# An attention and mixture-of-experts layer: weights by chunk, loads on other queues, a clearing in pieces

## The chip, the core and the metric

The kernel runs on one core of a Trainium2 chip. The metric is the device time of one execution in microseconds (us), as the median of several runs. The engines that matter here are TensorE (PE in the profile: matmul), VectorE (DVE), ScalarE (ACT), GpSimd (POOL) and SyncE (SP), which here only issues transfers. Transfers run on 16 DMA engines, fed by the queues of SyncE, ScalarE and GpSimd.

## The reference

A block of a transformer on 8 batches of 256 tokens of width 256, in float32, with modulation by a condition `c`:

```python
mod = (_silu(L0_c) @ L0_wmod).reshape(L0_c.shape[0], 6, 1, -1)
sa, ca, ga, sb, cb, gb = (mod[:, 0], mod[:, 1], mod[:, 2], mod[:, 3], mod[:, 4], mod[:, 5])
...
h = _layernorm(x, axis=-1) * (1 + ca) + sa
x = x + ga * _L0_attn_ref(h, ...)      # 32 heads, 8 key/value heads, window 128, a sink per head
h = _layernorm(x, axis=-1) * (1 + cb) + sb
x = x + gb * _L0_ffn_ref(h, ...)       # all 2048 tokens as one list
```

The second part routes each token to 6 of 64 experts, in 4 of 8 groups of experts, with room for 48 rows per expert over all tokens, in their order; what finds no room is dropped. Each expert computes `silu(rows @ w_gate) * (rows @ w_up) @ w_down` with an inner width of 96, and the weighted results go back to their tokens. A shared expert of the same width is added for all tokens.

## The kernel before

The program is three blocks, one after the other: setup, attention and experts. In each block every engine has its own list of instructions, ordered by semaphores; at the end of a block all five engines meet, and the next begins when the last has come.

**Setup.** SyncE loads the inputs and constants, ScalarE's queue the twelve pieces of the projection weights. TensorE computes the modulation, VectorE the statistics of the norms, and ScalarE, GpSimd and VectorE split the projection weights in two parts. At its end SyncE issues loads that are needed later, and then clears two tables in device memory from a tile of zeros: the rows that go to the experts (`xbuf`, 3,264 KB, L280) and the rows that come out of them (`ybuf`, 12,288 KB in one transfer, L282). The semaphore `zero_out` counts both; GpSimd waits for both before its first scatter into `xbuf`.

**Attention.** 66 rounds `n`, one for each batch `b` and key head `l` with an offset of two: `b, l = divmod(n - 2, 8)`. A round computes the scores of one group of heads, the softmax, the values of the round before and the output projection of the one before that. The routing and the shared expert of batch `b - 1` are spread over the rounds of batch `b`. In each, GpSimd scatters the rows of tokens with an indirect transfer into `xbuf` (L665), in the rounds l = 6 and 7. SyncE's queue holds the loads of modulation rows: `load_a` and `load_gate` (L586, L589), and `load_b` (L592), which waits until the shared expert of an earlier batch has been read.

After the last round each engine has an `end()`. VectorE does the last batch's routing, GpSimd first the products of the shared expert (`shared_act`, L660 and L662), which wait for VectorE's reciprocal of the gate (L1004), and then the last batch's scatters, as many as are needed; when all have landed it sets `rows_written`. SyncE's `end()` loads the experts' weights: a chunk is four experts, and 13 of 16 chunks have a slot. The first four slots lie where the projection weights were and may be filled once the last projection is done (`proj_done`); the other nine lie where attention's tiles were, and wait for the last product with `wo` (`op_done`, L1392). Each chunk is three transfers of 384 KB (L1533 twice, L1539). In these, the runs that are contiguous in device memory have 768 bytes (one expert's row pair of `w_gate` or `w_up`) or 1,024 bytes (a row of `w_down`). Behind all 39 stand, in the same queue, the wait for `rows_written`, four loads of the first chunks' rows (L1544) and two of metadata in runs of 64 bytes (L627).

**Experts.** Per chunk TensorE turns the rows (L1629), multiplies by gate and up (L1645), turns the hidden (L1659) and multiplies by down (L1671); ScalarE and VectorE work between, and GpSimd scatters the results into `ybuf` (L1838). SyncE, in a loop over the chunks `a`, loads the rows of chunk a + 4 when chunk a's have been turned, and then, as long as there are any, the weights of chunk a + 13 when chunk a is done. In the end the results are gathered by token (L1617), weighted and added.

## Time and profile before

| | us |
|---|---|
| median of 3 runs | 1029.32 |
| lowest and highest | 1026.76, 1029.41 |
| the profiled execution | 1033.57 |
| its span, first to last instruction | 1031.8 |
| busy: TensorE / VectorE / ScalarE / GpSimd | 820.5 / 756.3 / 575.4 / 419.1 |
| begin of the attention block, by GpSimd's first instruction | 56.87 |
| begin of the experts block, by TensorE's first instruction | 902.75 |

The profile shows one execution. Busy times are shares over stages with different limits, so a stage is read from its own stretch. A transfer has two times there: the issue, which keeps the issuing engine (shown as SPq, ACTq or POOL), and the landing. An issue can be long where the queue has not yet taken up the transfer before it.

### The profile page before, as it was taken

How to read it: one execution, taken by the hardware profiler on the slowest of the kernel's cores; microseconds unless marked ns; L12 is line 12 of the kernel's file. 1: busy time of each engine (PE TensorE's matmuls, PEld its weight loads, DVE VectorE, ACT ScalarE, POOL GpSimd, SP SyncE). 2: the span in 40 equal slices, each digit the busy share in tenths (PEclk: the TensorE clock that was granted, in tenths of full speed). 3: DMA queues.
4: the chain of work that ended last, by engine and by line, in shares of the span. 5: the costliest groups of instructions: out<-in, count | busy, mean ns of one | idle time of the engine just before them, and what ended most of it. 6: DMA issues, size and time to landing. Idle time of an engine off the chain costs nothing. (4 is left out here: it accounts for less than half of the span.)

```text
span 1031.8 us, 21946 instructions
## 1 busy us (share of the span) xinstructions
PE 820.5 (80%) x8135; PEld 656.7 (64%) x8135; DVE 756.3 (73%) x2031; ACT 575.4 (56%) x1777; POOL 419.1 (41%) x370
## 2 busy tenths in 40 slices
PE   3037999998999899988989998999899861078566
PEld 0036888786877778777768786877777740056354
DVE  3526777788889889889887888889788856056345
ACT  1215867775677567757765675687566720024422
POOL 1233332444734475266436544734374152015500
PEclk9569999999999999999999999999999985579889
DMA  9497000000100000000000000000000099965285
GB/s 301 137 371 241 1 13 1 23 12 7 49 21 12 7 27 2 12 5 25 12 1 6 22 12 3 4 21 2 3 24 2 2 203 234 212 168 143 68 326 219
DMA packets 69977, 76.16 MB, mean 74 GB/s; under 512 B 10771, under 2 KB 64299, under 8 KB 69872
## 3 DMA queue, kind: packets, MB, share of 16 engines
q1 hardware_dynamic: 58624, 65.43, 21.7%
q10 hardware_dynamic: 5440, 5.24, 1.5%
q0 software_dynamic: 5808, 4.09, 1.4%
q8 instruction: 66, 1.08, 0.4%
q14 instruction: 39, 0.32, 0.1%
HBM read 52.59 MB, written 34.66 MB: 85 GB/s over the span
## 5 line engine op out<-in xcount | busy, mean ns | idle before, releaser
L787 ACT ACTIVATE probs<-sc,neg_max 128x256 f32<-128x256 f32 x512 | 238.3, 500 | 32.6 <-DVE neg_max L907 32.6
L741 ACT ACTIVATE probs_t<-tb 128x512 f32<-128x512 f32 x256 | 140.0, 607 | 183.9 <-PE tb L1356 183.9
L650 POOL TENSOR_TENSOR rope_a<-rope_a,rope_b 128x512 f32<-128x512 f32 x80 | 103.6, 1295 | 290.0 <-DVE rope_b L895 289.2
L901 DVE TENSOR_REDUCE row_max<-sc 128x4 f32<-128x1024 f32 x128 | 155.3, 1213 | 32.1 <-PE sc L1344 31.8
L1356 PE MATMUL tb<-ident,probs 128*128 128x128 f32 x1024 | 137.6, 276 | 1.7 <-ACT probs_t L741 0.9
L1370 PE MATMUL tb<-probs_t,v 128*64 128x256 f32 x1024 | 128.0, 393 | 0.0
L1392 PE MATMUL op<-wo,heads_t 128*128 128x256 f32 x512 | 121.2, 380 | 0.8 <-DVE heads_t L930 0.8
L1356 PEld LDWEIGHTS tb<-ident,probs 128*128 128x128 f32 x1024 | 112.2, 141 | 12.5 <-issue 3.9
L787 ACT ACTIVATION_READ_ACCUMULATOR probs<-sc,neg_max 128x1 f32 x512 | 119.3, 233 | 0.0
L1344 PE MATMUL sc<-k_t,q_t 32*128 32x256 f32 x3072 | 110.7, 289 | 0.0
L1344 PEld LDWEIGHTS sc<-k_t,q_t 32*128 32x128 f32 x3072 | 97.7, 188 | 13.9 <-issue 13.9
L200 POOL TENSOR_TENSOR q_t<-rope_a,q_t 128x512 fp32r<-128x512 f32 x64 | 82.2, 1285 | 58.2 <-ACT q_t L763 58.1
L1319 PE MATMUL pj<-ht_hi,w_hi 128*128 128x256 f32 x320 | 98.5, 308 | 9.1 <-DVE rope_b L895 7.5
L1392 PEld LDWEIGHTS op<-wo,heads_t 128*128 128x128 f32 x512 | 92.3, 190 | 11.1 <-DVE heads_t L930 1.2
L665 POOL DMA_INDIRECT expert_rows_in<-h,scatter_index x89 | 88.8, 998 | 23.3 <-issue 23.2
L1370 PEld LDWEIGHTS tb<-probs_t,v 128*64 128x64 f32 x1024 | 69.7, 139 | 40.5 <-issue 12.9
L1319 PE MATMUL pj<-ht_lo,w_hi 128*128 128x256 f32 x320 | 91.6, 286 | 0.0
L1319 PE MATMUL pj<-ht_hi,w_lo 128*128 128x256 f32 x320 | 91.4, 286 | 0.0
L895 DVE SCALAR_TENSOR_TENSOR rope_a<-pj,bias,cos 128x256 f32<-128x256 f32 x160 | 76.2, 476 | 14.7 <-PE pj L1319 14.7
L895 DVE SCALAR_TENSOR_TENSOR rope_b<-pj,bias,sin 128x256 f32<-128x256 f32 x160 | 75.8, 474 | 0.0
L1319 PEld LDWEIGHTS pj<-ht_hi,w_hi 128*128 128x128 f32 x320 | 61.9, 193 | 13.4 <-issue 11.3
L930 DVE TENSOR_TENSOR heads_t<-tb,sums_t 128x512 f32<-128x512 f32 x64 | 43.9, 685 | 32.2 <-PE tb L1370 16.6
(198 smaller groups left out, 1477.6 us busy)
## 6 DMA issues: line engine op xcount, KB each, us to landing
expert_rows_out<-zero SPq DMA_DIRECT2D x1, 12288.0 KB, 50.1
gathered<-expert_rows_out SPq DMA_DIRECT2D x8, 1536.0 KB, 9.2
w_gate_up<-in_w_gate SPq DMA_DIRECT2D x16, 384.0 KB, 7.1
w_gate_up<-in_w_up SPq DMA_DIRECT2D x16, 384.0 KB, 10.9
w_down<-in_w_down SPq DMA_DIRECT2D x16, 384.0 KB, 10.9
expert_rows_in<-zero SPq DMA_DIRECT2D x1, 3264.0 KB, 17.4
w_raw<-in_wqkv ACTq DMA_DIRECT2D x12, 256.0 KB, 11.7
mod_b<-modulation SPq DMA_DIRECT2D x8, 384.0 KB, 3.7
```

The source lines that it names most:

```text
L200: return dve_or_pool.tensor_tensor(lo, full, hi.bitcast(F32), ALU.subtract)
L650: nc.gpsimd.tensor_tensor(rope_a[:, job.par], rope_a[:, job.par], rope_b[:, job.par], ALU.add).then_inc(roped, 1)
L665: nc.gpsimd.indirect_dma_start(xbuf, bass.IndirectOffsetOnAxis(ap=scatter_index[:, i, j:j + 1], axis=0), h2[:, b % 2, i], None, bounds_che ...
L741: nc.scalar.activation(dst, tb[bank][:, :], ACT.Copy).then_inc(drained[bank], 1)
L787: nc.scalar.activation(probs[:, par, i, h], sc[:, h, i], ACT.Exp, bias=neg_max[:, par, h, i:i + 1], accum_out=row_sum[:, par, h, i:i + 1]) ...
L895: nc.vector.scalar_tensor_tensor(out, pj[:, e * S:(e + 1) * S], k["bias"][:, job.u, e:e + 1], table, ALU.add, ALU.mult).then_inc(pj_read, 1)
L901: nc.vector.tensor_reduce(row_max[:, par, heads], sc[:, heads], AX.X, ALU.max).then_inc(row_max_done, 1)
L1319: last = nc.tensor.matmul(pj[:, e * S:(e + 1) * S], lhs, rhs, start=(j == 0), stop=(j == len(terms) - 1))
L1344: last = nc.tensor.matmul(sc[:, h, i], q_t[at, par, qp, e, i * P:(i + 1) * P], k_t[at, g, kp, e], start=False, stop=(e == 1 and qp == 1), ...
L1356: last = nc.tensor.transpose(tb[bank][:, j * S + i * P:j * S + (i + 1) * P], probs[:, par, i, h, j * P:(j + 1) * P], ident[:])
L1370: last = nc.tensor.matmul(out[c * D:(c + 1) * D, m], v[:, g, j, h * D:(h + 1) * D], probs_t[:, h, j], start=(j == 0 and m == 0), stop=(j = ...
L1392: last = nc.tensor.matmul(op[:, i], heads_t[:, m, i * P:(i + 1) * P], k["wo"][:, s * 2 + m], start=(s == 0 and i == 0 and m == 0), stop=(s ...
```

## The change

- The clearing of `ybuf` is taken out of setup. SyncE issues it in eight pieces in the rounds l = 2 and l = 6 of batches 0 to 3, each behind the scores of its round. GpSimd's first scatter waits for the clearing of `xbuf` alone, and all nine are waited for before `rows_written`.
- `load_b` goes from SyncE's queue to ScalarE's, at the end of the round l = 6 of its own batch.
- The weights come in two arrays laid out by chunk in device memory, `w_gate_up` and `w_down`. A chunk is two transfers (768 and 384 KB), each one contiguous piece of device memory, in runs of 6,144 and 4,096 bytes for a partition, under one semaphore.
- In SyncE's `end()` only the weights are left. The wait for `rows_written`, the four loads of rows and the two of metadata go to the end of ScalarE's `end()`.
- In the last batch, `shared_act` goes from GpSimd to VectorE.

The diff, cut to its core:

```diff
 def setup(...):
             sp.dma_start(xbuf.rearrange("(p n) m -> p n m", p=P),
                          k["zero"][:].unsqueeze(1).to_broadcast((P, SLOTS // P, ROW))).then_inc(late["zero_out"], 16)
-            sp.dma_start(ybuf.rearrange("(p n) m -> p n m", p=P),
-                         k["zero"][:, 0:M].unsqueeze(1).to_broadcast((P, B * S * K // P, M))).then_inc(late["zero_out"], 16)
 def attention(...), SyncE:
-            def load_b(b):
-                sp.dma_start(mod_b[:], mod_dram[bass.ds(b, 1), 3:6].to_broadcast((P, 3, M))).then_inc(mod_b_in, 16)
+            def clear_outputs(piece):
+                sp.dma_start(ybuf.rearrange("(q p n) m -> q p n m", q=PIECES, p=P)[piece],
+                             k["zero"][:, 0:M].unsqueeze(1).to_broadcast((P, B * S * K // P // PIECES, M))).then_inc(late["zero_out"], 16)
             def step(n, b, l):
+                if 0 <= b < PIECES // 2 and l in (2, 6):
+                    sp.wait_ge(scores_done, n + 1)
+                    clear_outputs(2 * b + l // 4)
...
                     load_gate(b)
-                    if b > 1:
-                        await_read(sp, ffn_unit(b - 2, "SD"))
-                    if b > 0:
-                        load_b(b - 1)
             def end():
-                await_read(sp, ffn_unit(B - 2, "SD"))
-                load_b(B - 1)
                 sp.wait_ge(proj_done, units[NG_ALL - 3, "first"].pj + 1)
                 for a in range(w["first"]):
-                    load_gate_up(sp, t, w, a)
-                    load_down(sp, t, w, a)
+                    load_weights(sp, t, w, a)
                 sp.wait_ge(op_done, NG_ALL)
                 for a in range(w["first"], w["held"]):
-                    load_gate_up(sp, t, w, a)
-                    load_down(sp, t, w, a)
-                sp.wait_ge(meta_cleared, 1)
-                sp.wait_ge(rows_written, 1)
-                for a in range(ROWS):
-                    load_rows(sp, early, xbuf, a)
-                for q in range(2):
-                    sp.dma_start(early["meta"][q * PAIR_ROWS:q * PAIR_ROWS + CAP],
...
+                    load_weights(sp, t, w, a)
 GpSimd:
                 if b == 0:
-                    pool.wait_ge(late["zero_out"], 32)
+                    pool.wait_ge(late["zero_out"], 16)
             def end():
-                shared_act(B - 1)
...
+                pool.wait_ge(late["zero_out"], 16 * (1 + PIECES))
                 pool.wait_ge(scattered, 16 * (NT * K * fb + counts[0] + counts[1]))
 ScalarE:
+            def load_b(b):
+                act.dma_start(mod_b[:], mod_dram[b:b + 1, 3:6].to_broadcast((P, 3, M))).then_inc(mod_b_in, 16)
             def step(n, b, l):
...
+                if b >= 0 and l == 6:
+                    if b > 0:
+                        await_read(act, ffn_unit(b - 1, "SD"))
+                    load_b(b)
             def end():
...
                 unit_out(units["end", "HST"], hs_t[:], S, F)
+                act.wait_ge(meta_cleared, 1)
+                act.wait_ge(rows_written, 1)
+                for a in range(ROWS):
+                    load_rows(act, early, xbuf, a)
+                for q in range(2):
+                    act.dma_start(early["meta"][q * PAIR_ROWS:q * PAIR_ROWS + CAP],
...
 VectorE, end():
                 sigmoid_gate(fb)
+                shared_act(dve, fb)
 the loads of weights:
-    for u, name in enumerate(("w_gate", "w_up")):
-        sp.dma_start(w["gate_up"][r][:, u], t[name].rearrange("e (p k) f -> p e (k f)", k=KM)[:, e])\
-            .then_inc(w["gate_up_in"][r], 16)
+def load_weights(sp, t, w, a):
+    r = a % w["held"]
+    sp.dma_start(w["gate_up"][r][:], t["w_gate_up"][a]).then_inc(w["weights_in"][r], 16)
+    sp.dma_start(w["down"][r][:], t["w_down"][a]).then_inc(w["weights_in"][r], 16)
 kernel(), the arrays:
+        "w_gate_up": np.stack([a["L0_ffn_w_gate"], a["L0_ffn_w_up"]]).reshape(2, NCHUNK, CHUNK, P, KM * F).transpose(1, 3, 0, 2, 4),
+        "w_down": a["L0_ffn_w_down"].reshape(NCHUNK, CHUNK, F, M).transpose(0, 2, 1, 3),
```

The first place is SyncE's queue around the end of setup, before. `expert_rows_in` is `xbuf`, `expert_rows_out` is `ybuf`; the branch that waits for a barrier is the begin of the attention block.

```order
L278 DMA token<-in_token 128x16
L280 DMA expert_rows_in<-zero 3072x1x272 [waits zeroed]
L282 DMA expert_rows_out<-zero 12288x1x256
L213 UNCONDITIONAL_BRANCH [waits const_in]
L583 UNCONDITIONAL_BRANCH [waits barrier_Pool_Activation_PE_DVE_SP_release]
L586 DMA mod_a<-modulation 128x512 [waits h_ready]
L589 DMA gate_a<-modulation 128x256
```

The same place of the changed kernel:

```order
L279 DMA token<-in_token 128x16
L281 DMA expert_rows_in<-zero 3072x1x272 [waits zeroed]
L214 UNCONDITIONAL_BRANCH [waits const_in]
L590 UNCONDITIONAL_BRANCH [waits barrier_Pool_Activation_PE_DVE_SP_release]
L593 DMA mod_a<-modulation 128x512 [waits h_ready]
L596 DMA gate_a<-modulation 128x256
L599 DMA expert_rows_out<-zero 1536x1x256 [waits scores_done] x2
```

The clearing of `ybuf` stands now behind the loads for the next batch, as two pieces of an eighth each.

The second place is SyncE's queue around the end of attention, before: the last weights, then the rows.

```order
L1533 DMA w_gate_up_296<-in_w_up 128x4x192
L1539 DMA w_down_297<-in_w_down 96x4x256
L1544 DMA rows<-expert_rows_in 96x2x256 [waits rows_written,meta_cleared]
L1544 DMA rows<-expert_rows_in 96x2x256 x3
L627 DMA meta<-expert_rows_in 48x32x16 x2
L404 UNCONDITIONAL_BRANCH
L1596 UNCONDITIONAL_BRANCH [waits barrier_Pool_Activation_PE_DVE_SP_release]
```

And in the changed kernel ScalarE's list at the same place:

```order
L759 ACTIVATE pos<-tb 128x128 [waits index_done,filled1]
L728 ACTIVATE hs_t<-pj 96x256 [waits proj_done]
L1534 DMA rows<-expert_rows_in 96x2x256 [waits rows_written,meta_cleared]
L1534 DMA rows<-expert_rows_in 96x2x256 x3
L863 DMA meta<-expert_rows_in 48x32x16 x2
L403 UNCONDITIONAL_BRANCH
L1691 UNCONDITIONAL_BRANCH [waits barrier_Pool_Activation_PE_DVE_SP_release]
```

The loads of rows and metadata stand behind ScalarE's last copy instead of behind SyncE's weights.

The third place is GpSimd's list where the last batch's scatters begin, before; `hs` are the products of the shared expert:

```order
L660 TENSOR_TENSOR hs<-sg,rs 128x192 [waits pj_read,sg_step]
L662 TENSOR_TENSOR hs<-hs,rs 128x192 [waits hs_step]
L665 DMA expert_rows_in<-h,scatter_index 3072x272 [waits index_done]
L665 DMA expert_rows_in<-h,scatter_index 3072x272
L726 TENSOR_LOAD n_scatters [waits scatters_counted]
```

In the changed kernel:

```order
L649 DMA expert_rows_in<-h,scatter_index 3072x272 [waits index_done]
L649 DMA expert_rows_in<-h,scatter_index 3072x272 x2
L649 DMA expert_rows_in<-h,scatter_index 3072x272 [waits index_done]
L649 DMA expert_rows_in<-h,scatter_index 3072x272
L708 TENSOR_LOAD n_scatters [waits scatters_counted]
```

The two products are gone from ahead of the last batch's first scatter (the second wait for `index_done`).

## Rows read from the trace of the kernel before

**Rows 1.** Page, part 2: busy share of the DMA engines in 40 slices (tenths).

```profile
DMA  9497000000100000000000000000000099965285
```

**Rows 2.** Timeline at setup's end: start, us, engine, line, operation [idle before <-releaser].

```profile
37.96 3.03 DVE L200 TENSOR_TENSOR w_lo<-w_raw,w_hi 128x512 fp32r<-128x512 f32 x5
...
45.65 10.57 SPq L282 DMA_DIRECT2D expert_rows_out<-zero  x1
56.87 0.53 POOL L713 MEMSET meta<- 128x512 f32 x1 [22.13 <-POOLq L213]
```

**Rows 3.** Timeline at attention's end: SyncE's issues, and TensorE's first work behind.

```profile
827.39 0.32 SPq L592 DMA_DIRECT2D mod_b<-modulation  x1
...
889.46 1.81 SPq L1539 DMA_DIRECT2D w_down<-in_w_down  x1
891.39 3.04 SPq L1544 DMA_DIRECT2D rows<-expert_rows_in  x4
894.47 7.83 SPq L627 DMA_DIRECT2D meta<-expert_rows_in  x2
...
902.75 0.89 PE L1629 MATMUL pt<-ident,rows 96*128 96x96 f32 x4 [33.79 <-PEq L404]
```

**Rows 4.** Timelines of VectorE and GpSimd: the last batch's indices, products and scatters.

```profile
861.36 0.16 DVE L1086 COPY h<-token 128x2 f32<-128x2 f32 x1
...
864.28 0.59 POOL L660 TENSOR_TENSOR hs<-sg,rs 128x192 f32<-128x192 f32 x1 [19.98 <-DVE sg L1004]
864.95 0.69 POOL L662 TENSOR_TENSOR hs<-hs,rs 128x192 f32<-128x192 f32 x1
865.79 1.02 POOL L665 DMA_INDIRECT expert_rows_in<-h,scatter_index  x1 [0.15 <-issue]
...
871.16 0.97 POOL L665 DMA_INDIRECT expert_rows_in<-h,scatter_index  x1 [0.30 <-issue]
```

**Rows 5.** Windows: busy of PE, PEld, DVE, ACT, POOL; granted clock, DMA share, GB/s.

```profile
102.00:115.00 13.00, 13.00 (x142) 11.37 (x139) 10.46 (x26) 10.12 (x35) 2.57 (x2) 1.00 0.00 1
...
838.00:864.00 26.00, 5.66 (x19) 3.60 (x18) 18.76 (x83) 2.89 (x6) 5.08 (x5) 0.61 1.13 229
864.00:891.00 27.00, 2.74 (x6) 1.41 (x6) 6.28 (x14) 0.38 (x1) 6.40 (x7) 0.50 1.08 241
...
901.00:902.00 1.00, 0.00 (x0) 0.00 (x0) 0.00 (x0) 0.00 (x0) 0.00 (x0) 0.50 0.21 68
...
996.00:1004.00 8.00, 6.66 (x30) 5.21 (x28) 3.97 (x8) 3.62 (x12) 0.00 (x0) 1.00 0.95 365
```

**Rows 6.** Page, part 6: the scatters of rows, count and median us to landing.

```profile
expert_rows_in<-h,scatter_index POOLq DMA_INDIRECT x89, 2.3
```

**Rows 7.** By line: ScalarE's issues (ns min/median/max), and landing of L1544's loads.

```profile
L1760 ACTq DMA_DIRECT2D out<-result x8: 378/458/462, 992.2 to 1029.2; - x8
...
L300 ACTq DMA_DIRECT2D w_raw<-in_wqkv x12: 425/582/2932, 3.2 to 14.0; - x12
...
DMA to landing us min/median/max: 2.4/6.1/10.6
```

**Rows 8.** By line: last projections and last products with wo (first to last start).

```profile
L1319 PE MATMUL pj<-ht_lo,w_hi x320: 277/281/416, 64.4 to 801.8; 128*128 128x256 f32 x160
...
L1392 PE MATMUL op<-wo,heads_t x512: 379/379/483, 105.2 to 837.8; 128*128 128x256 f32 x171
```

**Rows 9.** Timeline of TensorE in the experts block.

```profile
919.73 1.47 PE L1645 MATMUL pg<-w_gate_up,rows_t 128*64 128x192 f32 x16
925.17 0.87 PE L1629 MATMUL pt<-ident,rows 96*128 96x96 f32 x4 [3.97 <-DMA rows<-expert_rows_in]
...
937.85 1.47 PE L1645 MATMUL pg<-w_gate_up,rows_t 128*64 128x192 f32 x16
...
941.04 1.47 PE L1645 MATMUL pg<-w_gate_up,rows_t 128*64 128x192 f32 x16
```

**Rows 10.** The chain that ended last, there: start, us, what.

```profile
917.72 7.41 DMA rows<-expert_rows_in
```

More of the change, by code:

```diff
@@ L77 @@
 AHEAD = 2
+PIECES = 8
 TURN_BANKS = 2
@@ L192, in build @@
             k["zero"] = sa("zero", [P, ROW])
-            setup(nc, t, k, late, xbuf, ybuf, mod_dram)
-            attention(nc, t, k, w, early, late, xbuf, mod_dram)
+            setup(nc, t, k, late, xbuf, mod_dram)
+            attention(nc, t, k, w, early, late, xbuf, ybuf, mod_dram)
         experts(nc, t, w, early, x, ident, slot_weight, xbuf, ybuf, mod_dram)
@@ L208, in wait_alone, with setup @@
     eng.wait_ge(semaphore, value)
-def setup(nc, t, k, late, xbuf, ybuf, mod_dram):
+def setup(nc, t, k, late, xbuf, mod_dram):
     with ExitStack() as c:
@@ L386, in _, with attention @@
             last.then_inc(mod_done, 1)
-def attention(nc, t, k, w, early, late, xbuf, mod_dram):
+def attention(nc, t, k, w, early, late, xbuf, ybuf, mod_dram):
     x, ident = k["x"], k["ident"]
@@ L575, in residual, with shared_act @@
             eng.tensor_tensor(xb, xb, attn[:], ALU.add).then_inc(x1_done, 1)
+        def shared_act(eng, b):
+            eng.wait_ge(sg_step, 3 * b + 3)
+            await_read(eng, ffn_unit(b, "RS"))
+            eng.tensor_tensor(hs[:], sg[:, :, E:], rs[:, :, E:E + F], ALU.mult).then_inc(hs_step, 1)
+            eng.wait_ge(hs_step, 2 * b + 1)
+            eng.tensor_tensor(hs[:], hs[:], rs[:, :, E + F:], ALU.mult).then_inc(hs_step, 1)
         def add_shared(eng, b):
@@ L692, in step @@
                 if ffn and l == 4:
-                    shared_act(b - 1)
+                    shared_act(pool, b - 1)
                 if b >= 0 and l == 2:
@@ L867, in end @@
                 unit_out(units["end", "HST"], hs_t[:], S, F)
+                act.wait_ge(meta_cleared, 1)
[4 more added lines that the diff above has]
+                    act.dma_start(early["meta"][q * PAIR_ROWS:q * PAIR_ROWS + CAP],
+                                  xbuf.rearrange("(e two s) m -> two s e m", two=2, s=CAP)[q, :, :, M:]).then_inc(early["meta_in"], 16)
             rounds(step, start, end)
@@ L1509, in expert_weights @@
 def expert_weights(nc, ctx, base, end):
-    w = dict(gate_up=[], down=[], first=0, held=0, at=base, gate_up_in=[], down_in=[])
+    w = dict(gate_up=[], down=[], first=0, held=0, at=base, weights_in=[])
     w["sem"] = lambda n: ctx.enter_context(nc.semaphore(n))
@@ L1606, in _ @@
                     sp.wait_ge(down_done, a + 1)
-                    load_gate_up(sp, t, w, a + held)
-                    load_down(sp, t, w, a + held)
+                    load_weights(sp, t, w, a + held)
             sp.wait_ge(down_done, NCHUNK)
@@ L1634, in gate_up @@
                 par, r = a % 2, a % held
-                pe.wait_ge(w["gate_up_in"][r], 32 * loads(a))
+                pe.wait_ge(w["weights_in"][r], 32 * loads(a))
                 pe.wait_ge(turned_out, a + 1)
@@ L1663, in down @@
                 par, r = a % 2, a % held
-                pe.wait_ge(w["down_in"][r], 16 * loads(a))
                 pe.wait_ge(hid_t_done, a + 1)
```

16 lines of the change are left out of this document (1 added, 15 removed).

## The prediction

> **What bounds the kernel now.** I read the 40 slices of the page first, to find the stages in which the DMA engines are busy while the others are not, then the timelines of the stage ends, then the windows for rates. The slices show two such stages: the first four digits and the stretch that begins at slice 32, about 826 us [rows 1]. The program is three blocks, and at the end of each all engines meet. So a block ends with its slowest engine, and in both stretches that is SyncE, which does nothing but issue transfers.
>
> End of setup: VectorE ends its last split at 37.96 + 3.03 = 41.0 us, GpSimd idles 22.13 us. SyncE sits in the issue of the clearing of the output rows from 45.65 for 10.57 us, and 0.65 us after that the attention block begins, at 56.87 [rows 2].
>
> End of attention: the last scatter of rows is issued at 871.16 [rows 4], the last product with wo started at 837.8 [rows 8]. SyncE issues the experts' weights right behind the load of modulation at 827.39, the last one ends at 889.46 + 1.81 = 891.27; only then come the four loads of rows (to 894.43) and two of metadata (to 902.30). TensorE had idled 33.79 us when it began at 902.75 [rows 3]. That stretch is bound by the DMA engines: from 838 to 891 their busy share is above 1 at 229 to 241 GB/s [rows 5].
>
> Between them, the attention rounds are bound by TensorE: it is busy 13.00 of 13.00 us while ScalarE is busy 10.12 [rows 5].
>
> **Term 1, the clearing leaves setup.** The 12,288 KB transfer is cut into eight of 1,536 KB and issued by SyncE in the rounds, each behind a wait on a scores semaphore. What is late next at the end of setup is SyncE's clearing of the experts' rows, issued just ahead of 45.65. VectorE ended at 41.0, so SyncE stays the last, and the attention block begins 0.65 us behind its issue at 45.6, near 46.3: **−10.6 us**, the 10.57 of the row and the step of 0.05 ahead of it [rows 2]. In the rounds the pieces lie beside TensorE's work, on DMA engines whose digits there are 0 [rows 1]; behind a piece in SyncE's queue stand only the loads of modulation rows, two rounds or more ahead of their use. I cost them at nothing. If that cover failed, the price is at most what the clearing cost before, 10.6 us.
>
> **Term 2, the end of attention.** It has a chain of its own now.
> First GpSimd. Its two products for the shared expert (864.28 on) stood ahead of the last scatters and waited for a reciprocal of VectorE; they go to VectorE's queue, behind that reciprocal. The indices were complete at 861.36 + 0.16 = 861.52. With the step of 0.15 us seen ahead of the first scatter, that starts near 861.7 instead of 865.79, 4.1 us sooner, and the last ends at 871.16 + 0.97 − 4.1 = 868.0 [rows 4]. Landing takes 2.3 us in the median [rows 6]: the rows are written by about 870.4. VectorE gains two products (0.59 and 0.69 us on GpSimd [rows 4], no more than that here) and ends near 872, which is not the last.
> Then ScalarE. It waits for the rows now, with nothing queued behind but the block's end, and issues four loads and the two of metadata. One issue on its queue takes 0.46 us [rows 7]: four take 1.8 (872.3), the first of metadata 0.5 (872.8). The second is unknown on this queue. On SyncE's the two took 7.83 us together [rows 3], behind a backlog; with the backlog gone, four windows like that of 901 to 902 (share about 0.2, so little else in flight) show the first of them still being worked off for some 4 us [rows 5]. So it lies between 0.5 and 7.3 us; I take 4, the row of an empty queue, which gives 876.8, and 0.4 for the meeting of the engines (902.30 to 902.70 before): TensorE begins at **877.2** where it began at 902.75, **−25.5 us**. The ends are 873.7 and 880.5 (−29.0 and −22.2).
> This needs SyncE to be done by then. Its wait for the shared expert of batch 6 and the load of modulation (827.39 [rows 3]) are gone from ahead of the weights, so the first four chunks may go after the last projection, whose last products start at 801.8 [rows 8], 26 us sooner. The other nine wait for the last product with wo, 837.8 + 0.4 = 838.2. A chunk is three transfers of 384 KB, 1.18 MB, so nine are 10.6 MB. Before, a transfer read runs of 768 or 1,024 bytes from four experts; now a chunk lies in one piece, 6,144 and 4,096 bytes a partition. The nearest rows for such runs are the gathers at the end, 6,144 bytes a token: 365 GB/s at a share of 0.95 [rows 5]. At that rate the nine are in 29 us later, at 867; at 235 GB/s 45 us later, at 883, with the last issued some 8 us sooner, so near 875 (an estimate: a load of rows issued behind the weights landed up to 10.6 us later, an undisturbed one after 2.4 [rows 7], so the queue runs that far ahead). Either is ahead of ScalarE's 876.8.
> The Trainium skill, "DMA: Bandwidth & Descriptors", section "Specifications", asks for transfers of 512 bytes or more for line rate. By that rule runs of 768 bytes are long enough and the layout gives nothing; the windows of 229 to 241 GB/s at a full share beside 365 speak against it. What it would make of the time is the first rival.
>
> **Term 3, the experts.** From the fifth chunk's products (919.73) to the eighth's (937.85) are 18.1 us, where three of the later steps take 3 × 3.19 (937.85 to 941.04): 8.5 us are lost, because a load of rows is queued behind a chunk of weights. The fifth to be loaded takes 7.41 us and TensorE waits 3.97 for it [rows 9, 10]; two shorter waits and matmuls at a lower granted clock make up the rest. With two issues for three and 1.18 MB at 365 instead of 235 GB/s (3.2 for 5.0 us), each such load comes 1.8 to 2.3 us sooner. Two waits give that back whole or in part and some of the low clock goes with them: **−4 us**, between 0 (the rate stays) and −8.5 (no wait left).
>
> **The rest.** ScalarE issues eight loads of modulation in the rounds, at 0.46 us: 3.7 us if all lay on the path. TensorE has no gap there and ScalarE has three idle us in 13 [rows 5]: nothing. That its issues would block behind SyncE's long ones is not seen: in setup its twelve loads went out between 3.2 and 14.0 us with a median issue of 582 ns, while SyncE was loading too [rows 7].
>
> **Sum:** −10.6 − 25.5 − 4 = −40.1 us. Against the profiled execution's own 1033.57 us that gives 993.5. The median of the runs, 1029.32, lies 4.25 lower, so the forecast for it is **989 us**.
>
> **Rivals.**
> *The layout gives nothing.* The weights stay near 235 GB/s. They and the rows then share the engines until 883; the slowest row load before took 10.6 us [rows 7], from 870.5 that is 881, and term 2 falls to −21.7; term 3 is 0. Sum −32.3: 997 us. For it: the old runs are not tiny. Against: the gathers' 365 GB/s.
> *The rows still wait for the weights.* As above, but the rows and metadata on ScalarE's queue are only served when SyncE's queue is empty, and take the 11.4 us from 891.27 to 902.70 after the last weight issue, at 875 to 883: the block ends at 890, 13 us sooner than before, and the sum is −10.6 − 12.7 = −23: 1006 us. The Trainium skill, same page, section "Issuing engines are not separate DMA queues", says that another issuing engine only saves issue time, since all run on the same 16 DMA engines. The rows agree that these were full, but show the loads of rows standing behind 39 issues on one queue, which is issue time.
> *The clearing is not hidden*, and costs the rounds the same 10.6 us: the change does not do what it says, and 1000 us is left.
> *Slower than before.* A chunk in one contiguous piece is read slower than one spread over four experts. With term 1 in hand the attention block would have to end 10.6 us later than it did, at 913: nine chunks in 75 us, 141 GB/s. Below that the kernel gets slower, at 100 GB/s (106 us for the nine) by some 31 us (1060) and more in the experts. Against it: the gathers read contiguous pieces at 365.
>
> **How the numbers follow.** The forecast with its own bounds has 0.63 (its terms' ends give 981 to 997), the layout rival 0.20, the uncovered clearing 0.06, the rows behind the weights 0.06, slower 0.03, no change at all 0.02. Down to two in ten left out, the range is 982 to 1002. About 0.3% (3 us) is what a measurement of this kernel tells from no change. Faster 0.95, same 0.02, slower 0.03.
>
> **What would show it.** Right: attention begins near 46 us; TensorE's gap ahead of the first turned rows ends near 867 (877.2 less 10.6); the windows of the weights show over 330 GB/s; the wait for rows in the fifth chunk is under 2.5 us; the round's length is unchanged. Wrong: ScalarE's issue of metadata over 8 us, SyncE's last weight issue later than ScalarE's last, TensorE idle in the rounds with pieces, or weights at 240 GB/s or less.

## The result, and the profile after

The changed kernel took **999.72 us** in the median (995.35 to 1001.13) against 1029.37 for the kernel before on the same chip: a ratio of 0.9704, 95% interval 0.9663 to 0.9744, 29.65 us less. The forecast was 989, the range 982 to 1002. The profiled executions took 1033.57 and 1001.13 us, with spans of 1031.8 and 999.0; the 32.8 us between the spans are what follows.

**The end of setup.** The changed kernel's DMA slices (page, part 2) no longer have the two full digits behind the first ones of [rows 1], and busy slices now lie in the rounds:

```profile
DMA  9340102010411111020000000000000338964285
```

The timeline at the same place as [rows 2]: SyncE's last issue is the clearing of the experts' rows, and GpSimd starts the attention block at 45.68, not 56.87, **11.2 us sooner**.

```profile
44.43 0.61 SPq L281 DMA_DIRECT2D expert_rows_in<-zero  x1
45.68 0.52 POOL L697 MEMSET meta<- 128x512 f32 x1 [10.86 <-POOLq L214]
```

The line of the eight pieces (count, ns min/median/max, then landing): each is half a microsecond of SyncE's time.

```profile
L599 SPq DMA_DIRECT2D expert_rows_out<-zero x8: 512/522/525, 111.2 to 440.9; - x8
...
DMA to landing us min/median/max: 6.2/6.6/7.4
```

**The end of attention.** Windows as in [rows 5] (busy PE, PEld, DVE, ACT, POOL; clock, DMA share, GB/s). In the round TensorE is still busy 13.00 of 13.00 us, with a piece beside it at a DMA share of 0.20. The weights move at 244 to 307 GB/s at a full share, and the engines are full until about 869.

```profile
102.00:115.00 13.00, 13.00 (x138) 11.32 (x136) 10.56 (x26) 10.33 (x35) 4.54 (x4) 1.00 0.20 69
...
828.00:840.00 12.00, 4.80 (x12) 3.24 (x12) 7.94 (x26) 1.69 (x3) 3.94 (x4) 0.66 1.02 307
840.00:850.00 10.00, 0.55 (x6) 0.29 (x5) 7.67 (x50) 1.20 (x3) 0.00 (x0) 0.50 1.02 282
...
860.00:866.00 6.00, 0.00 (x0) 0.00 (x0) 0.00 (x0) 0.00 (x0) 0.00 (x0) 0.50 1.00 244
866.00:869.00 3.00, 0.00 (x0) 0.00 (x0) 0.00 (x0) 0.00 (x0) 0.00 (x0) 0.50 1.07 219
869.00:871.00 2.00, 0.00 (x0) 0.00 (x0) 0.00 (x0) 0.00 (x0) 0.00 (x0) 0.50 0.66 84
```

The timeline that answers to [rows 3, 4]: SyncE is done with the weights at 842.9, the last scatter is issued at 856.27, but ScalarE's loads of rows wait until 864.05. TensorE begins at 873.10 and not at 902.75: 29.65 us sooner, of which the attention block did 29.65 − 11.2 = **18.45**.

```profile
840.83 2.07 SPq L1530 DMA_DIRECT2D w_down<-in_w_down  x1
...
856.27 0.97 POOL L649 DMA_INDIRECT expert_rows_in<-h,scatter_index  x1 [0.30 <-issue]
864.05 2.54 ACTq L1534 DMA_DIRECT2D rows<-expert_rows_in  x4
866.62 6.00 ACTq L863 DMA_DIRECT2D meta<-expert_rows_in  x2
873.06 0.33 SPq L1588 DMA_DIRECT2D own_slot<-in_own_slot  x1
873.10 0.89 PE L1618 MATMUL pt<-ident,rows 96*128 96x96 f32 x4 [16.22 <-PEq L403]
```

**The experts.** TensorE's timeline, as [rows 9]: the fifth chunk's products start at 890.08, the eighth's at 905.28, 15.2 us for 18.1: **2.9 us** less. The first wait for rows is 2.67 us where it was 3.97, and two of 1.34 and 1.43 follow.

```profile
890.08 1.47 PE L1634 MATMUL pg<-w_gate_up,rows_t 128*64 128x192 f32 x16
894.22 0.72 PE L1618 MATMUL pt<-ident,rows 96*128 96x96 f32 x4 [2.67 <-DMA rows<-expert_rows_in]
...
898.81 0.72 PE L1618 MATMUL pt<-ident,rows 96*128 96x96 f32 x4 [1.34 <-DMA rows<-expert_rows_in]
...
903.49 0.72 PE L1618 MATMUL pt<-ident,rows 96*128 96x96 f32 x4 [1.43 <-DMA rows<-expert_rows_in]
905.28 1.47 PE L1634 MATMUL pg<-w_gate_up,rows_t 128*64 128x192 f32 x16
```

The load behind that first wait, in the chain of waits, takes 6.59 us where [rows 10] had 7.41:

```profile
887.58 6.59 DMA rows<-expert_rows_in
```

The sum: 11.2 + 18.45 + 2.9 = 32.55 of 32.8 us. Terms 1 and 3 were priced at 10.6 and 4, term 2 at 25.5. These are distances between one profiled execution of each kernel. The one before lies 4.2 us above its kernel's median, the one after 1.4 us, so the medians differ by less, 29.65.

### The profile page after: what moved, and what is told of

It reads as the page before. It is cut to its first block and busy times, and to the rows that moved or that the text cites. A ratio compares the mean times of both kernels' runs of the same rounds, so it can differ in the third digit from the quotient of the medians.

```text
span 999.0 us, 21935 instructions
## 1 busy us (share of the span) xinstructions
PE 818.0 (82%) x8135; PEld 655.6 (66%) x8135; DVE 756.7 (76%) x2033; ACT 575.4 (58%) x1777; POOL 417.3 (42%) x368
## 5 line engine op out<-in xcount | busy, mean ns | idle before, releaser
L770 ACT ACTIVATE probs<-sc,neg_max 128x256 f32<-128x256 f32 x512 | 238.3, 501 | 32.8 <-DVE neg_max L904 32.8
## 6 DMA issues: line engine op xcount, KB each, us to landing
w_gate_up<-in_w_gate_up SPq DMA_DIRECT2D x16, 768.0 KB, 10.6
```

Of the source, the lines that this page charges most:

```text
L770: nc.scalar.activation(probs[:, par, i, h], sc[:, h, i], ACT.Exp, bias=neg_max[:, par, h, i:i + 1], accum_out=row_sum[:, par, h, i:i + 1]) ...
```

## The experiments

Each kernel is the changed one with the edit shown. Times are medians, ratios are to the kernel before on the same chip, with 95% intervals; the four columns at the right are from each kernel's own profile. One kernel's runs lie up to 6 us from their median in most kernels and up to 9 in e10 and e11, so medians that differ by less than 3 us are not told apart, and 4 us are told apart only where the runs themselves barely overlap.

The rounds ahead of the end of attention vary as well. From the block's begin to the last matmul that counts the last batch's tokens (`tb<-sel`, here the rounds' end) they take 798.1 to 806.1 us in these profiles, 801.8 in the changed kernel and 802.1 in the kernel before, though no edit but e1's is meant to touch them. So a difference of a few us between begins of the experts can come from the rounds; the last column has that begin counted from the rounds' end.

```
kernel                  us       ratio (interval)         last scatter  loads of rows  experts     behind the
                                                          issued by     start          begin       rounds' end
changed                 999.72   0.9704 (0.9663-0.9744)   857.24        864.05         873.10      25.58
e1_clear_in_setup       1013.30  0.9859 (0.9816-0.9901)   869.29        876.42         884.04      24.87
e2_old_layout           1007.41  0.9782 (0.9741-0.9823)   858.64        865.46         875.99      27.08
e3_rows_on_sync         1001.42  0.9730 (0.9680-0.9781)   855.23        862.47         870.17      24.65
e4_shared_on_gpsimd     1002.36  0.9747 (0.9699-0.9794)   860.43        866.77         874.39      27.15
e5_four_chunks_later    998.87   0.9715 (0.9676-0.9755)   854.60        855.85         863.47      18.59
e6_meta_later           1001.78  0.9736 (0.9701-0.9771)   856.85        863.82         871.44      24.30
e7_gate_up_then_down    1001.08  one run                  859.75        864.04         871.66      21.61
e8_short_runs           1005.90  0.9762 (0.9728-0.9796)   861.74        867.90         876.39      24.38
e10_no_drain_at_end     1002.00  0.9736 (0.9689-0.9782)   853.84        860.64         865.96      21.83
e11_one_transfer        996.63   0.9681 (0.9638-0.9724)   854.08        855.67         863.28      18.92
e12_both                992.49   0.9634 (0.9609-0.9660)   853.87        855.55         860.06      15.90
e13_rows_ahead          988.54   0.9595 (0.9569-0.9621)   853.94        855.48         860.02      15.80
```

### The parts of the change, one undone at a time

**Clearing back in setup.**

```diff
 # setup, behind the clearing of xbuf
+sp.dma_start(ybuf..., k["zero"]...).then_inc(late["zero_out"], 16)
 # attention, SyncE's step
-if 0 <= b < PIECES // 2 and l in (2, 6):
-    sp.wait_ge(scores_done, n + 1)
-    clear_outputs(2 * b + l // 4)
```

> The changed kernel with one part undone: the clearing of the output rows stands in setup again as one transfer of 12,288 KB. The theory that this part is worth what its issue cost and that the eight pieces cost the rounds nothing: attention begins 11.2 us later (56.9 instead of 45.68), all else stays, and the median is 1011 us where the changed kernel has 999.7. The rival that the pieces cost the rounds something: the rounds are shorter without them, and the kernel loses clearly less than 11 us, 1001 to 1008.

1013.30 us, 13.6 more. In its timeline the one transfer blocks SyncE for 10.06 us and attention begins at 56.11: term 1 is what the pieces bring, and the rounds hide them: without pieces they take 803.1 us to their end, with them 801.8.

```profile
45.39 10.06 SPq L283 DMA_DIRECT2D expert_rows_out<-zero  x1
56.11 0.52 POOL L696 MEMSET meta<- 128x512 f32 x1 [21.60 <-POOLq L214]
```

**The old layout.**

```diff
-sp.dma_start(w["gate_up"][r][:], t["w_gate_up"][a])...
-sp.dma_start(w["down"][r][:], t["w_down"][a])...
+for u, name in enumerate(("w_gate", "w_up")):
+    sp.dma_start(w["gate_up"][r][:, u], t[name].rearrange("e (p k) f -> p e (k f)", k=KM)[:, e])...
+sp.dma_start(w["down"][r][:], t["w_down"].rearrange("e f m -> f e m")[:, e])...
```

> The changed kernel with the old layout of the experts' weights: three transfers a chunk in runs of 768 and 1,024 bytes, all else as changed. Theory A, the rate of the weights decides the end of attention: at some 235 instead of 286 GB/s the nine late chunks are in 8 us later, the rows and metadata too, and the waits for rows in the experts block come back by 3: about 1009 us. Theory B, the long packets of the new layout hold up the small transfers beside them (scatters land after 6.8 us, not 2.3): with short ones the scatters land within 4 us, ScalarE's first load of rows is issued by 861.5 instead of 864.05, and the kernel loses 3 us or less, or wins.

1007.41 us: the layout is worth 7.7 us. The weights move at 253 to 264 GB/s at a share of 1.07 to 1.13, and ScalarE's metadata takes 8.19 us. The row loads start 6.8 us behind the last scatter, just as with the new layout, so the length of a packet does not set that landing. The cost is not where theory A had most of it. Behind the rounds' end the experts begin 1.5 us later than in the changed kernel, not 8; from the first turned rows to the end of the last product with `w_down` the experts then take 69.2 us for 64.3, with waits for rows of 4.69 and 2.78 us.

**Rows and metadata back on SyncE's queue, behind the weights.**

```diff
+# SyncE, behind the last load_weights
+sp.wait_ge(meta_cleared, 1)
+sp.wait_ge(rows_written, 1)
+for a in range(ROWS):
+    load_rows(sp, early, xbuf, a)
+for q in range(2):
+    sp.dma_start(early["meta"]..., xbuf...[q, :, :, M:])...
 # ScalarE
-act.wait_ge(meta_cleared, 1)
-act.wait_ge(rows_written, 1)
...
```

> The changed kernel with the loads of rows and metadata back on SyncE's queue, behind the weights. Theory A, the weights' backlog decides: SyncE has issued its last weight by 843, long before the rows are written, but on its queue rows and metadata come only after the last weight has been taken, near 869; the experts block begins at 876 to 879 instead of 873.1, about 1004 us. The rival that the place on the queue is what the change is worth: as before, 11.4 us after the last weights, experts near 881, 1008 us or more.

1001.42 us, no difference that these runs resolve, and the experts even begin sooner in its profile (870.17; 0.9 us of it behind the rounds' end). Both figures of the expectation were too high: once SyncE's issues no longer block, the queue that carries the rows does not matter here. The Trainium skill, "DMA: Bandwidth & Descriptors", section "Issuing engines are not separate DMA queues", says that another issuer saves only its issue time; this run agrees, at less than 3 us.

**The shared expert's products back on GpSimd.**

```diff
-shared_act(dve, fb)                # VectorE's end
+shared_act(pool, B - 1)            # GpSimd's end, ahead of the scatters
```

> The changed kernel with the shared expert's two products of the last batch back on GpSimd, ahead of the last scatters, which then begin 4 us later. Theory A, the backlog of weights decides when scatters, rows and metadata land: 0 to 2 us slower, 1000 to 1002. The rival that the chain of scatters, landing, rows, metadata is a chain of latencies: the whole 4 us are lost, 1004.

1002.36 us, 2.6 more, not resolved. In the profiles the last scatter is issued 3.2 us later than in the changed kernel and the experts begin 1.3 us later.

One part has no run of its own: none puts `load_b` back on SyncE's queue. In the kernel before, all weights stood behind it at 827.39 [rows 3]; in the changed kernel the first four chunks are issued from 790.66 on, during the rounds. They are 4.7 MB; at the 229 to 241 GB/s of [rows 5] that is an estimated 20 us of transfers taken out of the stretch that the DMA engines bound. How much of the 18.45 us comes from it was not measured.

### What holds the end of attention now

**Less backlog:** chunks 9 to 12 are loaded in the experts' loop.

```diff
-for a in range(w["first"], w["held"]):
+for a in range(w["first"], w["held"] - BACK):       # BACK = 4
...
-if a + held < NCHUNK:
-    sp.wait_ge(down_done, a + 1)
-    load_weights(sp, t, w, a + held)
+if held - BACK + a < NCHUNK:
+    if a >= BACK:
+        sp.wait_ge(down_done, a - BACK + 1)
+    load_weights(sp, t, w, held - BACK + a)
```

> The changed kernel with chunks 9 to 12 of the weights taken out of the end of attention: SyncE loads them in its loop of the experts block, one per turn behind the loads of rows of chunks 4 to 7, and chunks 13 to 15 in the three turns after that, where the wait for a free slot is long met. Theory A, the backlog of weights holds up the last scatters and the rows: five chunks are in by 848, scatters land after 2.3 us, ScalarE's first load of rows goes at 860 instead of 864, the experts block begins at 866 to 868 instead of 873.1, and the waits for rows in it shrink too since no load of rows stands behind a wait for a slot: 988 to 993 us. Theory B, landing and issues take what they take without any backlog: the block begins at 873 again and only the waits for rows gain, 996 or more.

The loads of rows start 1.25 us behind the last scatter instead of 6.8: the weights on the DMA engines held the scatters up. The experts begin 9.6 us sooner, at 863.47; 7.0 of these lie behind the rounds' end. The median is 998.87, within the spread, so the 988 to 993 of theory A are not reached. Rows and weights now meet in the experts' loop, but TensorE waits 5.5 us for rows there and 5.4 in the changed kernel, so this does not account for the rest. The profile is of the fastest of four executions (993.10); where the others lose the gain is not shown.

**Metadata loaded later,** by SyncE at the head of the experts' block.

```diff
-for q in range(2):
-    act.dma_start(early["meta"]..., xbuf...[q, :, :, M:])...        # attention's end
+for q in range(2):
+    sp.dma_start(early["meta"]..., xbuf...[q, :, :, M:])...         # experts' head
```

> The changed kernel with the two loads of metadata taken off ScalarE's queue at the end of attention; SyncE issues them first thing in the experts block, where VectorE needs them some 11 us after its begin. Theory A, the issue of the metadata (6.00 us) is the last link ahead of the block's end: the block begins at 867 instead of 873.1, and the kernel takes 994 us. Theory B, another link holds the end (in the run with the products on GpSimd ScalarE had issued by 870.4 and the block began at 874.4): it begins at 871 or later, 998 or more.

1001.78 us, so taking the metadata's 6.00 us off the end gave nothing that the times show. ScalarE is done at 865.75, and the block ends 5.6 us later all the same:

```profile
863.82 1.93 ACTq L1531 DMA_DIRECT2D rows<-expert_rows_in  x4
871.40 0.34 SPq L1585 DMA_DIRECT2D own_slot<-in_own_slot  x1
871.44 0.89 PE L1618 MATMUL pt<-ident,rows 96*128 96x96 f32 x4 [14.95 <-PEq L403]
```

From the first load of rows to SyncE's first issue in the next block are 7.58 us here. The same distance is 7.56 in e1 and e5 and 7.58 in e4 and e7, whatever ScalarE issues in between. Only where ScalarE needs longer for rows and metadata is it longer (9.01 in the changed kernel). The load of rows and GpSimd's way to the block's end start from the same event, the last scatter landed; so GpSimd was the suspect.

**The block's end without GpSimd's drain,** on top of the edit above.

```diff
-block = c.enter_context(nc.Block())                        # attention
+block = c.enter_context(nc.Block(no_gpsimd_drain=True))
```

> The changed kernel with the rows' meta columns loaded from SyncE at the head of the experts' block (as in e6) and with attention's block ended without the wait of GpSimd for its own DMA queue (the block's option no_gpsimd_drain). In six traces so far SyncE's first issue of the experts' block stands 7.56 to 7.65 us behind ScalarE's first load of rows, whatever ScalarE issues in between. Theory A: GpSimd's drain at the block's end is that link. Then the experts' block begins as soon as ScalarE has issued its four loads of rows, about 2.0 us behind their start and not 7.6: 5.6 us sooner than in e6, so 996 us against e6's 1001.8, or 997 to 993 beside the spread of single runs; part of it may go to row loads that land later. Theory B: something else (the gather of the engines, the fetch of the next block's code) holds the end: the distance stays 7.6 us and the time within 2 us of e6.

The distance falls from 7.58 to 2.51 us, so theory A holds: the end of the block waits some 7.6 us for GpSimd's drain of its DMA queue, behind scatters that GpSimd had already waited for. The time does not follow, 1002.00 us. Little was won at the begin: the rows, still behind the weights, land late, so TensorE begins 5.32 us behind the loads where it was 7.62 in e6. Most of the rest of the 5.5 us between the two begins, 3.0, lies ahead of the rounds' end. In the profiled execution the experts up to their last product then took 65.4 us for 62.8 in e6, and the combination at the end ran longer at a lower clock (last section).

```profile
860.64 2.02 ACTq L1531 DMA_DIRECT2D rows<-expert_rows_in  x4
863.15 0.34 SPq L1585 DMA_DIRECT2D own_slot<-in_own_slot  x1
...
865.96 0.91 PE L1618 MATMUL pt<-ident,rows 96*128 96x96 f32 x4 [12.48 <-DMA rows<-expert_rows_in]
```

### Why the weights do not reach the rate of the gathers

**All nine gate and up transfers first, then the nine down transfers.**

```diff
-load_weights(sp, t, w, a)
+sp.dma_start(w["gate_up"][a][:], t["w_gate_up"][a])...
+for a in range(w["first"], w["held"]):
+    sp.dma_start(w["down"][a][:], t["w_down"][a])...
```

> The changed kernel with the nine late chunks in another order: first all nine transfers of gate and up (768 KB, 128 partitions of 6,144 bytes), then all nine of down (384 KB, 96 partitions of 4,096 bytes), so that each has windows of its own. Theory A, the 96 partitions are what keeps the weights under the 365 GB/s of the gathers: gate and up run at 350 or more, down at some 200. Theory B, long runs read from device memory run at 280 to 300 either way, and the gathers were the wrong row to take the rate from.

Its windows speak for theory A and against B: 128 partitions of 6,144 bytes move at 403 to 416 GB/s, 96 partitions of 4,096 bytes at 245 to 264, both with the DMA engines full. Whether the partitions or the shorter run make the difference they do not tell.

```profile
836.00:840.00 4.00, 2.28 (x7) 1.70 (x8) 3.79 (x8) 0.60 (x1) 0.00 (x0) 0.50 1.03 403
840.00:844.00 4.00, 2.61 (x7) 1.53 (x5) 1.12 (x3) 0.93 (x2) 0.00 (x0) 0.50 1.01 416
844.00:848.00 4.00, 0.00 (x0) 0.00 (x0) 3.66 (x30) 0.00 (x0) 0.00 (x0) 0.50 1.01 414
848.00:852.00 4.00, 0.45 (x5) 0.29 (x5) 2.78 (x16) 0.28 (x1) 0.00 (x0) 0.50 1.04 245
852.00:856.00 4.00, 0.17 (x1) 0.08 (x1) 3.24 (x14) 0.00 (x0) 1.93 (x2) 0.50 1.04 264
```

The run shows a second thing. At these two rates the nine chunks take some 31 us, as they do here (in by 862). In the changed kernel, where the two forms alternate, the same 10.6 MB take some 42 us: SyncE's queue holds the 16 engines for 87.4% of the 44 us from 826 to 870, in e7 for 72.1%. So alternating costs some 7 us of all engines' time on top of the slower form; why is not shown. The loads of rows start 4.3 us behind the last scatter here, not 6.8.

**The new arrays, but in runs of 768 and 1,024 bytes,** four issues a chunk.

```diff
+for u in range(2):
+    sp.dma_start(w["gate_up"][r][:, u], t["w_gate_up"][a][:, :, u])...
+for j in range(2):
+    sp.dma_start(w["down"][r][:, j::2], t["w_down"][a][:, j::2])...
```

> The changed kernel with each chunk in one contiguous piece of device memory as changed, but read in runs of 768 and 1,024 bytes (the order inside a chunk is changed so that neighbouring runs go to different places). Theory A, the length of a run decides: the rate falls to the 250 to 260 GB/s that the run with the old layout shows, and the time is that run's, about 1007. Theory B, where the runs lie decides: 285 or more and about 1000 us.

1005.90 us and 253 to 274 GB/s at a share of 1.12 to 1.13: with short runs a contiguous chunk is as slow as the old arrays. So it is not the contiguous piece that the layout brought but the longer runs, and with them fewer transfers (e8 issues four a chunk for two). As in e2 the cost lies in the experts' block: 69.5 us from the first turned rows to the last product, for 64.3 (and 66.8 to 67.1 in e1, e3 and e7), while behind the rounds' end the experts begin 1.2 us sooner than in the changed kernel.

**One transfer of 128 partitions for a chunk,** down padded from 96.

```diff
-sp.dma_start(w["gate_up"][r][:], t["w_gate_up"][a])...
-sp.dma_start(w["down"][r][:], t["w_down"][a])...
+sp.dma_start(w["chunk"][r][:], t["w_chunk"][a])...    # 128 x 10,240 bytes
...
+"w_chunk": np.concatenate([
...
+    np.pad(a["L0_ffn_w_down"].reshape(NCHUNK, CHUNK, F, M).transpose(0, 2, 1, 3).reshape(NCHUNK, F, CHUNK * M),
+           ((0, 0), (0, P - F), (0, 0)))], -1),
```

> The changed kernel with gate, up and down of a chunk in one transfer of 128 partitions x 10,240 bytes, the down part padded from 96 to 128 partitions (11% more bytes, half the issues). Theory A: the transfers of w_down, 96 partitions x 4,096 bytes, are the slow ones (245 to 264 GB/s alone in e7, against 403 to 416 for gate and up). Then the late nine chunks move at 390 GB/s or more, 11.8 MB in some 30 us, and are in by about 860 instead of 869; the scatters of the last batch land within 3 us instead of 6.8, the experts begin about 869 instead of 873, and the time is 994 to 997 us. Theory B: it is the load as a whole (the writes of 96 or 128 partitions meet the same limit beside other work) that gives 250 to 300 GB/s: the padding then costs its bytes, 11% of some 40 us, the backlog ends 3 to 4 us later, and the time is 1001 to 1004 us.

996.63 us. The weights move at 410 to 430 GB/s and are in before 856: the nine late chunks take some 29 us, 13 less than in the changed kernel, with 11% more bytes. The loads of rows start 1.59 us behind the last scatter, and the experts begin at 863.28, of the 9.8 us 6.7 behind the rounds' end. The edit changes partitions, run length, number of transfers and their alternation at once.

```profile
836.00:840.00 4.00, 0.93 (x3) 0.21 (x1) 2.40 (x15) 0.93 (x2) 0.00 (x0) 0.50 1.02 430
...
848.00:852.00 4.00, 1.02 (x3) 0.60 (x4) 3.72 (x11) 0.38 (x1) 2.86 (x4) 0.50 1.01 423
852.00:856.00 4.00, 1.71 (x4) 0.81 (x3) 3.79 (x7) 0.00 (x0) 1.77 (x2) 0.50 0.41 157
```

### A faster version

**e11 with the block's end of e10.** The edits are those two.

> e11 (one transfer of 128 partitions for each chunk) and attention's block ended without GpSimd's drain, as in e10. In e11's trace ScalarE's loads of rows begin at 855.67, its last issue (of the meta columns) ends at 859.56, and the experts begin at 863.28, 7.6 us behind the loads. Theory: without the drain they begin when ScalarE is done and the first rows are in, about 859.6 to 860.5, 3 to 3.6 us sooner, and with no backlog the rows land in time, unlike in e10: 993 to 994 us against 996.6. Rival: as in e10, what is gained at the begin is lost in waits for rows and at the lower clock: 996 to 998 us.

992.49 us, 4.1 below e11, but on another chip and with intervals that overlap, so the times alone do not resolve it. The profiles show the begin of the experts 4.51 us behind the loads of rows instead of 7.61: with no backlog the drain is the end, and taking it away brings the 3 us that the expectation named.

**And the rows ahead of the weights in the experts' loop.**

```diff
-if a + held < NCHUNK:
-    sp.wait_ge(down_done, a + 1)
-    load_weights(sp, t, w, a + held)
+if LAG <= a < NCHUNK - held + LAG:                     # LAG = 2
+    sp.wait_ge(down_done, a - LAG + 1)
+    load_weights(sp, t, w, a - LAG + held)
```

> e12 with the last three chunks' weights issued two turns of the loop later, so that SyncE's load of rows for chunk a + 4 is issued as soon as chunk a is turned and doesn't stand behind a wait for the down products of a chunk and a transfer of weights. In e11's trace PE waits for rows three times, 1.69, 1.24 and 1.21 us, and the load of rows for chunk 6 is issued 2.4 us behind the end of the turn that frees its buffer. Theory: these waits go, 4.1 us, and the time is 989 to 990 us. Rival: they move to the chunks at which the weights are now loaded: 993 us, as e12.

**988.54 us**, 0.9595 of the kernel before and 11 us below the changed one. Its waits of TensorE have no line for rows in the experts' block any more, and from the first turned rows to the last product it takes 59.9 us for 64.3 in e12. At the end of attention ScalarE's issues are the bound again, 0.5 us ahead of the experts:

```profile
855.48 1.84 ACTq L1536 DMA_DIRECT2D rows<-expert_rows_in  x4
857.34 2.15 ACTq L864 DMA_DIRECT2D meta<-expert_rows_in  x2
859.99 0.33 SPq L1590 DMA_DIRECT2D own_slot<-in_own_slot  x1
860.02 0.89 PE L1620 MATMUL pt<-ident,rows 96*128 96x96 f32 x4 [6.45 <-PEq L404]
```

## Why the prediction was right, and where it was not

**The time, 999.72 us, lies in the range of 982 to 1002, but outside the 981 to 997 that the terms' own ends give.** The range holds it because the rivals had widened it, which is luck as far as the terms go. The gain was put at 40.1 us and is 29.65: 7.6 of the difference are the terms (32.55 in the profiles), 2.8 the step from one profiled execution to the medians.

**What bounds the kernel, and its views: right.** Both stretches in which SyncE issues were where the time went.

**Term 1 (10.6 us): right,** 11.2 in the trace, and e1 takes 13.6 us back. SyncE's issue of the load of bo ahead of it is shorter too (2.47 us for 3.70). The rounds did hide the pieces: TensorE stayed full, and ScalarE's eight issues of modulation cost nothing visible.

**Term 2 (25.5 us) is the step that failed: its mechanism held, its size was 18.45 us,** 7.1 short, outside its own bounds of 22.2 to 29.0. With term 1 as measured, the step had the rows written at 870.4 − 11.2 = 859.2, and the experts begun at 866.0. Part by part:
- *GpSimd's scatters 4.1 us sooner, the last issued by 868.0* (856.8 less term 1): 857.24, right in the trace, though e4 could not resolve what it is worth in time.
- *Landing 2.3 us:* 6.8, so 4.85 us of the 7.1 together with the small lateness above. The 2.3 of [rows 6] is the median of 89 scatters, nearly all of them from rounds with idle DMA engines; these last ones stood behind weights. e5 and e11, in which the weights are fewer or faster, give 1.25 and 1.59.
- *Four loads of rows 1.8 us, metadata 4.5:* 2.57 with the gap behind them, and 6.00, another 2.3 us, in the same backlog (3.89 together in e11).
- *Weights at 365 GB/s, with 235 as the other end:* 244 to 307. The gathers of [rows 5] were the wrong neighbour for down: they fill 128 partitions, down fills 96, and e7 shows that half of the transfers is at 403 to 416 GB/s and the other at 245 to 264. These rates do not explain all of it: the two forms in turn are slower than each by itself (e7). I had reasoned that even 235 GB/s would be ahead of ScalarE; what I left out is that a backlog delays the scatters themselves, and so ScalarE.
- *0.4 us for the meeting of the engines:* 0.48 behind ScalarE, but a link that I did not have stood right behind it. GpSimd's drain would have held the begin to 864.05 + 7.6 = 871.65 without any metadata (e6, e10). In the kernel before it was hidden behind SyncE's issues, the last of which ended at 902.30 [rows 3]; no row there shows it.

The Trainium skill, "SBUF — State Buffer", section "Door 1: The DMA port swizzle", says that the rate of a transfer depends on how many of 16 ports its partitions reach. By its table 96 partitions fill half of the ports fully and the other half to a half: an estimate from that page is three quarters of e7's 410 GB/s, some 308. e7 agrees in the direction and measures less, 245 to 264. The shorter run of 4,096 bytes cannot be all of it. In setup the kernel before loads `x` and the projection weights to 128 partitions, in runs of 1,024 bytes, and moves 347 to 348 GB/s with the engines full:

```profile
10.00:14.00 4.00, 4.00 (x6) 0.67 (x5) 0.00 (x0) 0.00 (x0) 0.00 (x0) 1.00 1.10 348
14.00:18.00 4.00, 2.60 (x6) 0.36 (x4) 0.00 (x0) 2.43 (x3) 1.80 (x2) 1.00 1.10 348
18.00:22.00 4.00, 0.00 (x0) 0.00 (x0) 1.74 (x6) 0.00 (x0) 0.68 (x1) 0.86 1.10 347
```

A quarter of the run length in 128 partitions is faster than 4,096 bytes in 96. This points to the partitions, but no run changes their number alone; e11 changed more.

**Term 3 (4 us): of the right sign, its size not settled.** The one pair of profiles gives 2.9, and both effects it named are there, the load behind a chunk takes 6.59 for 7.41 us. But from the first turned rows to the last product the kernel before takes 67.3 us, the changed one 64.3, and e1, e3, e4 and e7, whose experts' block is the changed one, take 67.1, 67.0, 63.7 and 66.8. What was not seen is what e13 removes: SyncE waited for the down products of a chunk before it issued the next load of rows, and that order is worth 3.95 us between e12 and e13 (4.4 in the profiles, up to the last product).

**The rivals.** "The layout gives nothing" had 997 us, nearer to the time than the forecast, but for a wrong reason: e2 shows that the layout gives 7.7. Against the rule of 512 bytes that stood behind it (the Trainium skill, "DMA: Bandwidth & Descriptors", section "Specifications"), the rows decide: runs of 1,024 bytes move at 347 to 348 GB/s in setup and runs of 6,144 at 403 to 416 in e7, both in 128 partitions with the engines full. In e8 short runs alone bring the weights to 253 to 274, with the 96 partitions of down among them. "The rows still wait for the weights" was the other half of the truth, though its place was wrong: it is the scatters on GpSimd's queue that wait, and e3 shows that the queue of the row loads makes no difference. The clearing is hidden (e1), and nothing came near the slower case.

## What to carry to other kernels

When a transfer is sped up or moved, ask what else will stand behind its bytes on the DMA engines: a landing time read where these are idle is no price for the same transfer beside a backlog. Take the rate for a new transfer from rows with the same number of partitions, the same run length and the same neighbours in the queue, and pad to 128 partitions where the bytes allow. At a block's end write down what every engine still does after its last visible instruction, since a cost that another engine covers today becomes the bound when that engine gets out of the way.

## What the runs showed of the hardware

- **The end of a block costs 7.6 us behind GpSimd's scatters,** though GpSimd had waited for their landing; without the drain it is 2.5 us or whatever ScalarE still issues (e6, e10). It stands in no row of any engine's instructions.
- **A full DMA share is not one rate.** At a share of 1.01 to 1.13 the 16 engines moved 245, 258, 282 or 430 GB/s, by the form and the order of the transfers. Setting 12 us of down against 12 us of gate and up in e7, 861 packets of 3.5 KB in the mean and 901 of 5.5 KB took the same engine time: a packet of down takes 0.23 us (16 engines x 12 us x 1.026 / 861) and one of gate and up 0.21. The queue's rows for 848 to 860 and for 834 to 846 (packets, MB, share of the 16 engines):

```profile
q1 hardware_dynamic: 861, 3.05, 102.6%
...
q1 hardware_dynamic: 901, 4.91, 100.6%
```

- **TensorE's granted clock goes with the spread of single runs, and the combination at the end is one place where it differs.** Of e11's six executions the fastest, 988.64 us, has a mean granted clock of 0.947 and the slowest, 999.03, one of 0.927; the other four lie in order between. Windows of e10's profile: three pairs of 16-matmul groups fill 9.72, 10.00 and 8.72 us at a granted clock of 0.70 to 0.81, partly at 1.2 GHz and partly at 2.4; the later group at 1.00, which is 2.4 GHz, takes 3.69, or 7.4 a pair. TensorE had idled 14.87 us for the first gather ahead of the first pair, and about 3 us ahead of each of the next two pairs and of that group, there behind ScalarE's `diag`. From the last product of the experts (929.43) to the end this took 68.6 us, where the changed kernel took 63.5 (from 935.48).

```profile
946.00:956.00 10.00, 9.72 (x32) 7.78 (x32) 3.14 (x6) 0.00 (x0) 0.00 (x0) 0.73 0.69 288
...
959.00:969.00 10.00, 10.00 (x32) 8.02 (x32) 3.41 (x7) 2.44 (x8) 0.00 (x0) 0.70 0.83 321
972.00:981.00 9.00, 8.72 (x32) 7.11 (x32) 3.68 (x8) 2.47 (x9) 0.00 (x0) 0.81 0.92 364
983.00:988.00 5.00, 3.69 (x16) 2.96 (x16) 1.54 (x3) 3.17 (x11) 0.00 (x0) 1.00 0.99 381
```
